# Attention stages of a fused decoder: tokens and keys one unit ahead, values projected in the next group's body, keys of the third cross attention spread in two pieces

## The chip, the cores and the metric

One NeuronCore of a Trainium2 chip runs the whole program. The metric is the device time of one execution in microseconds (us). The engines are TensorE (PE, with its weight loads as PEld), VectorE (DVE), ScalarE (ACT), GpSimd (POOL) and SyncE (SP), which here only issues transfers. Each engine takes its instructions in the order of the program; engines hand work to one another by semaphores, which the kernel writes out by hand.

## The reference, cut to what matters

Twelve layers are added one after another to `x`, 8192 tokens (128 sequences of 64) of 128 features: attention, cross attention and feed forward, four times. The changed stages compute this:

```python
x = x + L0_attn(ln(x))            # L0A: 16 heads of 8, one shared key and value head, rope, causal
x = x + L0_xattn(ctx, ln(x))      # L0X: 8 heads of 16, keys and values projected from ctx (256 wide)
x = x + L1_xattn(ctx, ln(x))      # L1X: 8 heads of 16, keys and values are ctx itself, no projection
x = x + L1_ffn(ln(x))             # L1F: 8 experts of 64, two picked, and a shared one of 64
x = x + L2_xattn(ln(x), ctx)      # L2X: 16 heads of 8, keys are ctx's and x's own, 128 in all
x = x + L2_ffn(ln(x))             # L2F: 8 experts of 176, two picked, and a shared one of 352
x = x + L3_attn(ln(x))            # L3A: 16 heads of 8, causal

def attention(q, k, v):           # per sequence and head
    w = softmax(q @ k.T * scale + mask)
    return (w @ v) @ w_out + b_out
def moe(x):                       # L1F, L2F: every expert is computed, weights are zero but for two
    return sum(w[e] * ((silu(x @ wg[e]) * (x @ wu[e])) @ wd[e]) for e in experts) + shared(x)
```

## The kernel before, in words

`x` stays in SBUF. A stage runs over 16 groups of 512 tokens (8 sequences). `woven(ph, i, front)` is the body for group `i` on each engine; it also prepares group `i + 1`, whose semaphores it reaches through `front.at`, and finishes what is left of group `i - 1` through `late`. In front of the first group stands a body with `i` None that only prepares; the last has no `front`.

An attention body runs over units `u` of two sequences: 4 units, or 8 half units in L2X. A unit passes these steps:
- `scores(u)` on TensorE (L1261), in two halves of PSUM banks 2 to 5; it is issued one unit ahead (two in L2X)
- `shifted(u)` on VectorE (L1922): maximum (L1941) and subtraction (L1943) of each half, in L0X and L1X after adding the mask (L1937); it sets `scores_read`
- `Exp` on ScalarE (L889), `sums(u)` on VectorE (L1945 to L1955), normalisation on GpSimd (L668)
- `turn(u)` on TensorE (L1287), the copy `turned(u)` on ScalarE (L877), `values(u)` on TensorE (L1298)
- for the whole group: `heads_out` (L880), `project_out` (L1313) and `add_out` (L1863), which adds to `x`; all of it in the body of the next group, at units 1 and 2

For the group ahead: `norm_stats` and `norm_scale` on VectorE at unit `units - a.lead` and one later (`lead` is 4, in L2X 5), `turn_context`, `turn_tokens` (L1209) with the copies `ctxt_out` and `xnt_out`, `project_keys` and `keys_in`, `project_queries` and `queries_in`, and `spread_keys` (L793). That last one writes each head's keys, masked, into its own columns: 4 activations in L0A and L3A, 2 in L0X and L1X, 16 in L2X (4 heads, own and context keys, two places each). It waits until all scores of the present group are out, and sets `kbd_ready`, for which `scores(0, True)` waits at the end of the body. `project_values` runs in two halves that share the bank `OB` with keys and queries; `v_hold` copies each half out, and `v_out` (L837) spreads the values in the next body at unit 1. In L1X and L2X values also come by transfer, and SP's loop (L618) waits for `v_ready` before it loads the next ones, and then loads the masks.

The order in a queue is the order of the calls. Before, TensorE's body in L0A is: `scores(1)`, `turn(3)` and `values(2)` of the group before; `scores(2)`, `turn(0)`, `values(3)`, `project_out`, `turn_tokens`; `scores(3)`, `project_keys`, `turn(1)`, `values(0)`; `project_queries`, `values(1)`, next `scores(0)`, `turn(2)`, `project_values` twice.

The two mixtures of experts compute tiles of 128 hidden columns, 5 in L1F and 14 in L2F: gate, weights and up products in `tile(f)` (L1432), `silu(f)` on ScalarE (L952), `hidden(f)` on VectorE (L2073: L2086 and L2091), `down(f)` (L1426). Tiles 0 and 1 of the next group are made at the end of the body. The routing of the next group, `route` on VectorE (L1981), is a generator whose steps are dealt out over the tiles by `slots` (L68).

## Time and profile before

| | us |
|---|---|
| median of 3 runs | 7184.51 |
| lowest and highest run | 7166.8, 7193.07 |
| the profiled execution's own time | 7173.45 |
| its span | 7171.6 |
| mean granted clock of TensorE | 0.832 |

The profiled execution lies 11.06 us under the median; 1.85 us of it lie outside the span. Over the span TensorE is busy 5283.0 us, VectorE 4560.8, ScalarE 2724.6 and GpSimd 2115.7. The stages stand in the span about so: L0A from 152, L0X from 637, L1X from 3190, L1F from 3530, L2X from 4323, L2F from 5123, L3A from 5841 to 6324 us. A timeline lists instructions by start and length, neighbours of one line merged with their count; in brackets stands how long the engine had been idle and what released it. A wait says which step came last; only waits on the way to the next group's first scores set the time.

### The profile page before, as it was taken

How to read it: one execution, taken by the hardware profiler on the slowest of the kernel's cores; microseconds unless marked ns; L12 is line 12 of the kernel's file. 1: busy time of each engine (PE TensorE's matmuls, PEld its weight loads, DVE VectorE, ACT ScalarE, POOL GpSimd, SP SyncE). 2: the span in 40 equal slices, each digit the busy share in tenths (PEclk: the TensorE clock that was granted, in tenths of full speed). 3: DMA queues.
4: the chain of work that ended last, by engine and by line, in shares of the span. 5: the costliest groups of instructions: out<-in, count | busy, mean ns of one | idle time of the engine just before them, and what ended most of it. 6: DMA issues, size and time to landing. Idle time of an engine off the chain costs nothing.

```text
span 7171.6 us, 100996 instructions
## 1 busy us (share of the span) xinstructions
PE 5283.0 (74%) x32744; PEld 2887.2 (40%) x32744; DVE 4560.8 (64%) x9523; ACT 2724.6 (38%) x4375; POOL 2115.7 (30%) x1754
## 2 busy tenths in 40 slices
PE   0877776399677777766677776777799988765696
PEld 0444555255222222224333674544444444443232
DVE  2785555233599899988655567777666657865123
ACT  0444332133365666544333114555333334521232
POOL 0222111463355555542100002333200002311653
PEclk9887766699889998975588878888899988965897
DMA  7000100122100000001100000000000000010124
GB/s 267 0 0 16 31 26 11 42 66 73 33 0 0 0 0 0 0 17 41 25 0 0 0 0 14 12 9 12 3 0 0 0 30 0 0 62 14 52 65 115
DMA packets 182020, 185.45 MB, mean 26 GB/s; under 512 B 33321, under 2 KB 157050, under 8 KB 180868
## 3 DMA queue, kind: packets, MB, share of 16 engines
q1 hardware_dynamic: 163460, 145.93, 6.9%
q0 software_dynamic: 18432, 37.92, 1.6%
q8 instruction: 68, 1.11, 0.1%
q14 instruction: 60, 0.49, 0.0%
HBM read 141.67 MB, written 71.63 MB: 30 GB/s over the span
## 4 chain that ended last, share of the span: by engine, by line
issue 52%; PE 17%; POOL 14%; DVE 10%; SPq 2%; ACT 2%; DMA 1%; POOLq 0%; DVEq 0%; ACTq 0%
POOL work L668 4%; DVE work L2271 3%; POOL work L713 3%; PE banks L1744 3%; PE banks L1747 3%; POOL moe_x L748 3%; PE banks L1755 2%; PE banks L1186 2%; PE banks L1542 2%; PE banks L1604 1%; SPq L554 1%; POOL sel L668 1%; POOL rstd L674 1%; POOL moe_y L762 1%; PE banks L1699 1%
## 5 line engine op out<-in xcount | busy, mean ns | idle before, releaser
L713 POOL TENSOR_TENSOR work<-work 128x512 f32<-128x512 f32 x512 | 712.4, 1393 | 538.4 <-DVE work L2271 406.8
L1604 PE MATMUL banks<-work,squares 128*128 128x512 f32 x1024 | 619.3, 696 | 239.9 <-POOL work L713 237.5
L668 POOL TENSOR_TENSOR work<-work,att_small 128x1024 f32<-128x1024 f32 (+1 forms) x224 | 343.6, 1534 | 1144.1 <-DVE att_small L1955 1144.1
L2488 DVE TENSOR_TENSOR sel<-sel,banks 128x512 f32<-128x512 f32 (+1 forms) x320 | 194.0, 606 | 755.6 <-PE banks L1747 719.1
L674 POOL TENSOR_TENSOR rstd<-vare,power 128x4 f32<-128x4 f32 x144 | 145.0, 1007 | 1789.9 <-DVE vare L1854 1785.3
L877 ACT ACTIVATE work<-banks 128x1024 f32<-128x1024 f32 (+1 forms) x320 | 273.0, 853 | 867.1 <-PE banks L1294 867.1
L1294 PE MATMUL banks<-squares,work 128*128 128x128 f32 x1408 | 279.3, 354 | 301.0 <-POOL work L668 301.0
L1099 ACT ACTIVATE banks<-work,l1w 128x512 f32<-128x512 f32 x512 | 345.9, 688 | 287.8 <-DVE work L2271 285.7
L2086 DVE TENSOR_TENSOR work<-work,banks 128x512 f32<-128x512 f32 (+1 forms) x304 | 208.8, 687 | 359.8 <-ACT work L957 351.2
L1941 DVE TENSOR_REDUCE att_small<-banks 128x8 f32<-128x512 f32 (+1 forms) x512 | 348.8, 681 | 132.0 <-PE banks L1282 131.9
L1604 PEld LDWEIGHTS banks<-work,squares 128*128 128x128 f32 x1024 | 175.8, 206 | 615.0 <-POOL work L713 557.1
L762 POOL DMA_INDIRECT moe_y<-work,block_ids x320 | 307.6, 961 | 389.0 <-DVE work L2474 297.0
L1186 PE MATMUL banks<-squares,work 128*128 128x128 f32 x960 | 196.7, 338 | 303.6 <-DMA work<-moe_x 192.9
L1294 PEld LDWEIGHTS banks<-squares,work 128*128 128x128 f32 x1408 | 213.1, 181 | 430.5 <-POOL work L668 385.5
L957 ACT ACTIVATE work<-banks 128x512 f32<-128x512 f32 (+1 forms) x304 | 181.4, 597 | 455.3 <-PE banks L1447 455.0
L1447 PE MATMUL banks<-xnt,small 128*128 128x512 f32 (+1 forms) x608 | 342.5, 647 | 10.7 <-ACT work L948 10.7
L1186 PE MATMUL banks<-squares,xn 128*128 128x128 f32 x576 | 128.6, 364 | 300.5 <-DVE xn L1859 268.3
L1282 PE MATMUL banks<-work 32*64 32x256 f32 (+1 forms) x4096 | 298.0, 409 | 68.3 <-DVE work L1902 26.1
L1167 ACT ACTIVATE sel<-banks 128x512 f32<-128x512 f32 (+1 forms) x320 | 170.4, 532 | 444.6 <-PE banks L1744 443.6
L1429 PE MATMUL banks<-work,small 128*128 128x512 f32 (+1 forms) x608 | 323.6, 614 | 14.5 <-DVE work L2091 14.5
L2271 DVE TENSOR_TENSOR_SCAN work<-banks,work 128x512 f32<-128x512 f32 x256 | 310.5, 1217 | 35.9 <-ACT banks L1099 33.2
L2271 DVE TENSOR_TENSOR_SCAN work<-banks,big 128x512 f32<-128x512 f32 x256 | 311.6, 1217 | 34.1 <-ACT banks L1099 27.0
(361 smaller groups left out, 12374.5 us busy)
## 6 DMA issues: line engine op xcount, KB each, us to landing
moe_x<-in_blank SPq DMA_DIRECT2D x32, 645.0 KB, 10.1
work<-moe_x SPq DMA_DIRECT2D x64, 258.0 KB
work<-in_ctx SPq DMA_DIRECT2D x32, 512.0 KB, 3.8
moe_y<-in_blank SPq DMA_DIRECT2D x16, 512.0 KB, 9.3
sel<-in_ctx SPq DMA_DIRECT2D x32, 256.0 KB, 4.1
big<-in_ffn_l SPq DMA_DIRECT2D x1, 6144.0 KB, 20.8
big<-in_ffn_l SPq DMA_DIRECT2D x1, 5168.0 KB, 15.1
moe_y<-work,block_ids POOLq DMA_INDIRECT x320, 2.2
```

The costliest lines, as they stand in the source:

```text
L668: eng.tensor_tensor(e, e, over(att_small[:, 2 + u % 2, 0:a.n // a.keys], a.keys), ALU.mult)\
L713: eng.tensor_tensor(wk(16 + s % 2), wk(14 + s % 2), wk(18 + s // 2 % 2), ALU.mult)\
L762: eng.indirect_dma_start(d["moe_y"], bass.IndirectOffsetOnAxis(block_ids[:, j, t:t + 1], 0), block_y[j % 2][:, t * P:(t + 1) * P], None).t ...
L1099: eng.activation(banks[:, MAMBA_DECAY + h, :], wk(8 + h), ACT.Exp, scale=l1w[:, h, 4 + n:5 + n])\
L1186: ins = eng.transpose(dst[:, t * P:(t + 1) * P], src, ident)
L1282: ins = mm(banks[b * SEQ:(b + 1) * SEQ, 2 + g, 0:w], qt[part, s * SEQ:(s + 1) * SEQ], a.keys_of(s)[part], start=ph not in (L0A, L3A), stop ...
L1294: ins = eng.transpose(probs_bank[:, j * P:(j + 1) * P], a.sc[u % 4][:, j * P:(j + 1) * P], ident)
L1429: mm(banks[:, 7, :], wd[0:r, f, :], wk(3 + f % 2)[0:r], start=f == 0, stop=f == tiles - 1).then_inc(S["down_done"].sem, 1)
L1447: mm(banks[0:r, 2 + f % 2, :], wg[:, f * P:f * P + r], xnt[:, :], start=True, stop=True)\
L1604: ins = mm(banks[:, MAMBA_Y + h, :], ident, wk(16 + h), start=n == 0, stop=n == D_STATE - 1)
L1941: link(eng.tensor_reduce(mh, raw, AXX, ALU.max))
L2271: eng.tensor_tensor_scan(wk(14 + h), banks[:, MAMBA_DECAY + h, :], db[st % 2][:, h * 512:(h + 1) * 512], 0.0, ALU.mult, ALU.add).then_inc( ...
```

## The change

- In all attentions `turn_tokens` stands before `values` of the last unit and before `project_out`, and ScalarE copies the tokens before `heads_out` and `v_out`.
- In L0A, L0X and L3A `project_keys` moves from unit 2 to unit 1, before `project_out`; `project_queries` from unit 3 to unit 2. VectorE's `keys_in` moves before `add_out`.
- `project_values` and `v_hold` move from the end of the body into the next body at unit 0: the halves stand around `values(2)` of the group before (in L2X `values(6)`), behind `scores(1)`.
- In L2X ScalarE spreads the keys of heads 0 and 1 before `Exp` of unit 6, and those of heads 2 and 3 after `turned(5)`.
- In L1F and L2F `silu(1)` and `hidden(1)` of the next group move from the end of the body into that group's own body. In L1F the router stands at tile 1, and the steps of the routing are dealt 3, 3, 3 over tiles 1, 2 and 3 (before, 3 and 6 over tiles 2 and 3).

The diff, cut to its core:

```diff
@@ slots
-    route = [2, 2, 2, 3, 3, 3, 3, 3, 3] if ph == L1F else list(range(3, 12))
-    return dict(stats=0, scale=first, turn=first + 1, router=first + 2, route=route, ranks=8,
+    route = [1, 1, 1, 2, 2, 2, 3, 3, 3] if ph == L1F else list(range(3, 12))
+    return dict(stats=0, scale=first, turn=first + 1, router=1 if ph == L1F else first + 2, route=route, ranks=8,
@@ scalar, spread_keys
-                for h in range(a.hq):
+                for h in heads:
...
-                ins.then_inc(S["kbd_ready"].sem, 1)
+                if heads[-1] == a.hq - 1:
+                    ins.then_inc(S["kbd_ready"].sem, 1)
@@ scalar, attend
-                    if front and u == units - a.lead + 3:
+                    if ph == L2X and front and u == units - 2:
                         eng.wait_ge(*at("scores_psum", 2 * units))
-                        spread_keys(a, front)
+                        spread_keys(a, front, (0, 1))
...
-                    if front and u == units - 1 and ph != L1X:
-                        v_hold(a, front, 0)
+                    if u == 0 and late and ph != L1X:
+                        v_hold(a, Front(ph, i, 0), 0)
+                        v_hold(a, Front(ph, i, 0), 1)
+                    if front and u == units - 2:
+                        if ph != L2X:
+                            eng.wait_ge(*at("scores_psum", 2 * units))
+                        spread_keys(a, front, (2, 3) if ph == L2X else None)
...
+                    if front and u == units - a.lead and turns:
+                        ctxt_out(a, front.at, 0)
+                    if front and u == units - a.lead + 1:
+                        if turns == 2:
+                            ctxt_out(a, front.at, 1)
+                        xnt_out(ph, front.at)
                     if u == 1:
                         if late:
                             heads_out(late)
@@ tensor, attend
-                    if front and u == units - a.lead + 2 and ph != L1X:
-                        if ph == L0X:
-                            eng.wait_ge(*at("v_held", 2))
+                    if front and u == units - 3 and ph == L2X:
                         project_keys(a, front.at)
-                    if front and u == units - a.lead + 3 and ph != L1X:
+                    if front and u == units - 2 and ph != L1X:
                         project_queries(a, front.at)
...
+                    if front and u == units - a.lead + 1:
+                        if turns == 2:
+                            turn_context(a, front.at, 1)
+                        if ph in (L0A, L3A):
+                            eng.wait_ge(*at("v_held", 2))
+                        turn_tokens(ph, front.at, turns)
+                    if u == 0 and late and ph != L1X:
+                        project_values(a, at, 0)
...
                     elif late:
                         values(units - 2 + u, late, None)
+                    if u == 0 and late and ph != L1X:
+                        project_values(a, at, 1)
+                    if front and u == units - 3 and ph in (L0A, L0X, L3A):
+                        if ph == L0X:
+                            eng.wait_ge(*at("v_held", 2))
+                        project_keys(a, front.at)
                     if u == 1 and late:
                         project_out(late)
...
-                    if front and u == units - 1 and ph != L1X:
-                        project_values(a, front.at, 0)
-                        project_values(a, front.at, 1)
@@ vector, attend
+                    if front and u == units - 2 and ph != L2X:
+                        keys_in(ph, front.at)
                     if u == 2 and late:
                         add_out(i - 1, late, HEADS)
...
-                    if front and u == units - a.lead + 2:
+                    if front and u == units - 3 and ph == L2X:
                         keys_in(ph, front.at)
@@ vector, feed_forward
-                    if f >= 2:
+                    if f >= 1:
                         hidden(f, at)
...
                     hidden(0, front.at)
-                    eng.wait_ge(*at("down_done", tiles))
-                    hidden(1, front.at)
```

## Rows read from the trace of the kernel before

**Rows 1.** Windows by stage: L0A, L0X, L1F, L2X, L2F; columns start:end, length, engines' busy us.

```profile
155.00:610.00 455.00, 366.36 (x4284) 219.12 (x4284) 337.15 (x617) 212.38 (x300) 126.39 (x74) 0.86 0.00 0
620.00:1165.00 545.00, 389.09 (x3950) 273.29 (x3942) 293.25 (x790) 201.91 (x407) 85.38 (x79) 0.72 0.09 27
...
3500.00:3960.00 460.00, 336.81 (x1067) 149.00 (x1067) 241.92 (x821) 141.50 (x219) 22.31 (x22) 0.80 0.01 2
...
4330.00:5110.00 780.00, 577.09 (x6575) 378.29 (x6576) 601.87 (x1024) 415.89 (x650) 254.22 (x141) 0.86 0.03 10
5130.00:5820.00 690.00, 650.43 (x1839) 296.64 (x1840) 422.04 (x1124) 219.92 (x344) 15.10 (x15) 0.98 0.00 0
```

**Rows 2.** Timeline of POOL: one mark a group (L0A; L1F; L2X), first and last of 15.

```profile
177.02 1.01 POOL L674 TENSOR_TENSOR rstd<-vare,power 128x4 f32<-128x4 f32 x1 [20.80 <-DVE vare L1854]
...
588.19 1.01 POOL L674 TENSOR_TENSOR rstd<-vare,power 128x4 f32<-128x4 f32 x1
...
3557.20 1.01 POOL L674 TENSOR_TENSOR rstd<-vare,power 128x4 f32<-128x4 f32 x1 [24.24 <-DVE vare L1854]
...
3938.89 1.01 POOL L674 TENSOR_TENSOR rstd<-vare,power 128x4 f32<-128x4 f32 x1 [24.17 <-DVE vare L1854]
...
4363.71 1.01 POOL L674 TENSOR_TENSOR rstd<-vare,power 128x4 f32<-128x4 f32 x1
...
5048.19 1.01 POOL L674 TENSOR_TENSOR rstd<-vare,power 128x4 f32<-128x4 f32 x1
```

**Rows 3.** Groups by line and form: GpSimd's normalisation of one unit (busy, mean ns, idle).

```profile
L668 POOL TENSOR_TENSOR work<-work,att_small 128x1024 f32<-128x1024 f32 x128 | 242.9, 1898 | 555.9 <-DVE att_small L1955 555.9
```

**Rows 4.** Timeline of one group of L0A; columns start us, us, engine, line, operation.

```profile
400.24 2.54 ACT L806 ACTIVATE work<-work,headmask 128x512 f32<-128x512 f32 x4
...
409.30 1.09 PE L1250 MATMUL banks<-squares,xnt 128*64 128x128 f32 x16
...
411.38 0.69 DVE L1941 TENSOR_REDUCE att_small<-banks 128x8 f32<-128x512 f32 x1 [1.06 <-PE banks L1282]
...
412.16 1.09 PE L1294 MATMUL banks<-squares,sel 128*128 128x128 f32 x8
...
417.56 1.97 PE L1294 MATMUL banks<-squares,work 128*128 128x128 f32 x8 [1.90 <-POOL work L668]
...
425.79 0.75 DVE L1892 TENSOR_SCALAR work<-banks,cols 128x512 f32<-128x512 f32 x1 [2.39 <-PE banks L1660]
```

**Rows 5.** Timeline of one group of L0X, VectorE's two long waits.

```profile
851.52 0.75 DVE L1888 SCALAR_TENSOR_TENSOR work<-banks,cols,work 128x512 f32<-128x512 f32 x1 [5.62 <-PE banks L1220]
...
868.61 0.42 DVE L1937 TENSOR_TENSOR work<-banks,work 128x256 f32<-128x256 f32 x1 [6.61 <-PE banks L1282]
```

**Rows 6.** Timeline of one group of L1X: spread of values, and the mask.

```profile
3305.08 1.32 ACT L852 ACTIVATE work<-sel,headmask 128x512 f32<-128x512 f32 x2
...
3312.28 0.29 DVE L1876 CAST work<-work 128x256 f32<-128x256 int32 x1 [1.46 <-DMA work<-in_mask_i]
```

**Rows 7.** Timeline of one group of L2X: first key piece, turned probabilities, next S0.

```profile
4721.20 0.61 ACT L806 ACTIVATE sel<-work,headmask 128x384 f32<-128x384 f32 x1
...
4728.52 1.00 ACT L877 ACTIVATE work<-banks 128x1024 f32<-128x1024 f32 x1
...
4732.59 0.69 DVE L1941 TENSOR_REDUCE att_small<-banks 128x4 f32<-128x512 f32 x1 [2.48 <-PE banks L1282]
```

**Rows 8.** Timeline of two groups of L1F: tokens' turn, logits, table load, silu, down.

```profile
3697.46 1.11 PE L1186 MATMUL banks<-squares,xn 128*128 128x128 f32 x4 [3.99 <-DVE xn L1859]
...
3703.25 0.19 DVE L1990 TENSOR_REDUCE rt<-banks 128x4 f32<-128x32 f32 x1 [0.73 <-PE banks L1406]
...
3704.27 1.28 ACT L957 ACT_TABLE_LOAD   x1 [0.34 <-PE banks L1447]
...
3705.57 0.60 ACT L957 ACTIVATE work<-banks 128x512 f32<-128x512 f32 x1
...
3738.40 2.07 PE L1429 MATMUL banks<-work,small 64*128 64x512 f32 x2 [0.95 <-DVE work L2091]
```

More of the change, by code:

```diff
@@ L791, in transposed, with spread_keys @@
                 eng.activation(xnt[:, :], NB, ACT.Copy).then_inc(S["xnt_ready"].sem, 1)
-            def spread_keys(a, front):
+            def spread_keys(a, front, heads=None):
                 at = front.at
                 m = 4 if a.dh == 8 else 10
-                if a.ph != L1X:
+                heads = range(a.hq) if heads is None else heads
+                if a.ph != L1X and heads[0] == 0:
                     eng.wait_ge(*at("kt_ready"))
                 sources = [a.ctxt[:, 0:NT]] if a.ph == L1X else [a.ctxt[:, 0:NT], kt] if a.ph == L2X else [kt]
-                for h in range(a.hq):
+                for h in heads:
                     for k, src in enumerate(sources):
@@ L909, in attend @@
                         eng.wait_ge(*at("xn_moved_on"))
-                    if front and u == units - a.lead and turns:
-                        ctxt_out(a, front.at, 0)
-                    if front and u == units - a.lead + 1:
-                        if turns == 2:
-                            ctxt_out(a, front.at, 1)
-                        xnt_out(ph, front.at)
-                if front:
-                    if ph != L1X:
-                        v_hold(a, front, 1)
-                else:
+                if not front:
                     turned(units - 1, at, late)
@@ L982, in feed_forward @@
                 eng.activation(wk(7), banks[:, 7, :], ACT.Copy).then_inc(S["yt_ready"].sem, 1)
-                if front:
-                    silu(1, front.at)
             def woven(ph, i, front):
@@ L2116, in feed_forward @@
                     hidden(0, front.at)
-                    eng.wait_ge(*at("down_done", tiles))
-                    hidden(1, front.at)
                 add_out(i, at)
```

10 lines of the change are left out of this document (1 added, 9 removed).

## The prediction

> **What bounds the kernel now.** I read the stretches by stage first [rows 1], then the marks at which groups follow one another [rows 2], and last the timelines of one group of each stage that the change touches [rows 4 to 8]. No engine is full in the attention stages: TensorE is busy 366 of 455 us in the first attention, 389 of 545 in the first cross attention, VectorE 337 and 293. So each stage goes by a ring: the shortest round through the engines' queues from one group's first scores to the next group's. TensorE's granted clock is the second thing to see: 0.86, 0.72, 0.80 and 0.86 of full in stages whose engines wait, against 0.98 in the second mixture of experts (L2F), where TensorE is busy 650 of 690 us. The 1.2 GHz level doubles a turn of probabilities, 1.97 against 1.09 us [rows 4], and it follows waits. From the marks, a group takes (588.19-177.02)/14 = 29.4 us in L0A, though the drawn one took 27.3; (5048.19-4363.71)/14 = 48.9 us in L2X; (3938.89-3557.20)/14 = 27.3 us in L1F [rows 2]. Fifteen of the sixteen groups of a stage have a group ahead to prepare, so every price below is multiplied by 15.
>
> **L0A and L3A (27.3 us drawn).** Write S0 for the start of VectorE's first shift of a group. VectorE waits 1.06 us for the second unit's scores, which stood behind the value projections, and 2.39 us for the keys [rows 4]. Both waits go: `project_values` now follows `scores(1)`, and the tokens are turned before `values` and `project_out`. But the projections are not off the path; they enter another ring. In the new order: S0, its unit and the sums, 4.2 us; GpSimd's normalisation, 1.9 [rows 3]; then, in TensorE's queue, turn 1.0, first half of values 1.4 (16 matmuls in 1.09 plus the bias [rows 4]), ScalarE's copy 0.6, second half 1.4, `scores(2)` 1.8, turn 1.0, ScalarE's copy of the turned probabilities and of the tokens 1.0+0.7, keys 1.0, `project_out` 1.1, `scores(3)` 1.8, queries 1.1, turn 1.1, ScalarE's copy 1.0, the spread of keys 2.5 [rows 4], and 1.4 until the scores reach VectorE. Sum 26.4 us with every matmul at full clock. The old ring ran S0, stats, second unit, scaling (13.9 us), then turn, copies, output, tokens, keys, spread: 27.3, of which some 0.9 was the half-rate turn and values after a wait of 1.90 us [rows 4], so 26.4 too. What is late next is thus not VectorE but TensorE's queue: `turn(1)` stands behind `project_out`, `scores(3)` and `project_queries`, and the spread behind that turn's copy. I take 0 for both stages. The bounds are -1.0 a group (no half rate in the new ring) and +2.0 (13.7 us of TensorE's work now lie on it instead of about 9, and a half-rate stretch costs its length again).
>
> **L0X.** VectorE waits 6.61 us for the second unit's scores behind both value projections, and 5.62 us for the keys [rows 5]. The same ring argument, each step at full clock (the projections by twice the matmuls of L0A's, 2.25 us): before, turn 0.6, values 2.25+1.2+2.25, scores and unit 3.1, sums and normalisation 2.1, turn, values, copies and output 4.8, second context turn 1.1, tokens 1.3, keys 2.9, third unit to sums 4.9, normalisation 1.1: 27.6. After: unit and sums 3.6, normalisation and turn 1.7, values 2.25+1.25+2.25, ScalarE's second hold, kept tokens and first context copy 2.4, second context turn, ScalarE's copies, tokens 3.9, keys 2.0, output 2.5, scores 0.5, unit, queries, mask and sums 5.0: 26.7 with rounding. That is -0.9 at full clock; with 11.4 instead of 12.2 us of TensorE's work in the ring, the 0.72 clock adds a little. I take -1.5 a group, -22 us; bounds 0 and -5 (both value projections at full clock).
>
> **L1X.** Nothing is projected here; only the tokens' turn and its copy go ahead of `values`, `heads_out` and `v_out`. ScalarE waits there for TensorE and then copies the tokens before it spreads values. `v_out` (1.32 us [rows 6]) ends 0.9 us later, by one token turn and its hand-over at the low clock. SP is queued behind `v_ready`: two value transfers, then the two masks. VectorE waits for that mask already, 1.46 us [rows 6], so the delay goes straight into the group: +0.9, +13 us. Bounds 0 and +1.2.
>
> **L2X.** The values move as in L0A; from S0 to `add_out` I get 15.5 us against 15.3. The spread of the keys, 16 activations from 4721.20 to 4727.67, is cut in two. `exp(6)` now comes after eight of them (4.0 us, pairs of 0.61 and 0.39 that start 0.8 apart, as heads 2 and 3 take as long), and gets VectorE its sums 1.6 us earlier. But `turned(5)` cannot start before its turn ends, 4728.5, where it starts now [rows 7], and the other eight follow it: `kbd_ready` at 4729.5+4.0 = 4733.5 instead of 4727.7. The next scores wait for it; S0 follows at 4734.7 instead of 4732.59 [rows 7]. That is +2.1; in two other groups of the stage, whose marks lie 49 us apart and not 48, the same sum gives +2.3 and +3.0. With the 0.2 above I take +2.5, +38 us; bounds +1.0 and +3.5.
>
> **L1F and L2F.** `hidden(1)` moves from ahead of `add_out` to behind the scaling, where VectorE waits for TensorE: -0.4. Routing of L1F starts a tile earlier. Let T be the tokens' turn (3697.46). Logits reach VectorE at T+5.8 [rows 8]; in the new order the router follows the tokens' copy, at T+3.6 at half rate (T+2.9 at full), but tile 2 stands behind the router, so its gate comes 2 us later. Working VectorE's queue on from there (softmax and first pick 2.1, `hidden(2)` 1.4 from T+6.3, nine small steps 2.0, `hidden(3)` 1.4, five casts 1.1, `hidden(4)` 1.4) the last down projection starts at T+13.7 instead of T+14.7, tile 0 at T+14.6 instead of 15.75. So -1.6 a group. Half of the groups have a second half-rate stretch at 3738.40, where the down projection takes double [rows 8], after a wait that the new order fills; some of these should go. I take -2.6, -39 us; bounds -1.0 and -3.8. ScalarE's switch from Exp back to Silu now stands ahead of `silu(2)`: the load starts at 3704.27 and the activation at 3705.57, so it costs 1.3 us and no more [rows 8]. The Trainium skill (ScalarE: Activation LUTs, What ACT_TABLE_LOAD costs) puts a drain of 1.38 us on top, 2.66 in all; by that L1F would gain 1.4 us a group less, but the trace shows no such drain. L2F: `hidden(1)` comes behind the statistics, the second tile's weights wait 1.3 us for it, and that lands in the 2 us that TensorE waited for the tokens anyway: 0, bounds -3 and +5 us. The stage's TensorE is full, so an error here would count.
>
> **The sum.** 0 - 22 + 13 + 38 - 39 + 0 = -10 us on the profiled execution's own 7173.45 us, 7163. That execution lies 11 us under the median of the runs, 7184.51, so I forecast 7174 us.
>
> **The rivals.** *The clock comes back.* Denser work in L0X and L1F drops half-rate stretches: L0X -3.5, L1F -3.6 a group, L0A and L3A -0.3. 15*(-3.5-3.6-0.6)+13+38 = -65 us: 7120. For it: the waits of 6.61 and 5.62 us, and the wait before 3738. Against: the new order has waits too, 2.6 us before the last normalised unit is turned in L0A, and two of a good 1 us around the context turns in L0X. *The clock takes more* (the slower end). TensorE's queue becomes the ring of L0A and L3A, and it waits 2.6 us (S0+3.6 to S0+6.2) just ahead of its longest run. It decides if that wait costs the clock in most groups: turn and values double, +1.7 a group, 30 groups, +51; with L0X and L1F at -0.6 and -1.4 (-30), L2X +3.0 (+45) and L1X +13: +79 us, 7263. For it: a wait of 1.90 us stood ahead of the fall in the drawn group [rows 4], and 29.4 against 27.3 shows other groups losing 2 us. Beside it, the Trainium skill (TensorE: Matmul & The Clock Gate, HAM oscillation) says that bursts of matmuls between waits are each thrown back to the low clock; that rule speaks for this rival, and the clock of 0.72 in L0X agrees. *It doesn't do what it says:* the waits only trade places everywhere, L2X and L1X included: 0, 7184.
>
> **How the numbers follow.** The sum's case 0.42, own range 7150 to 7200; clock comes back 0.28; clock takes more 0.23; nothing 0.07. Half a per cent, 36 us, is about what a measurement of this kernel can tell from no change, so faster means under 7149, slower over 7220. The first rival lies in the former but for a little, the slower one in the latter but for a little; the sum's case gives each a little: faster 0.29, same 0.47, slower 0.24. The range 7110 to 7240 takes the sum's case, nothing, and most of the nearer half of each clock case.
>
> **What would show it.** In L0A and L3A VectorE's waits of 1.06 and 2.39 us are gone and one of 3 us stands before S0, released by TensorE. In L0X the wait of 6.61 us moves to the third unit, about 4 us, and that for keys shrinks. In L1X the wait for the mask grows by 0.9 us or VectorE's mask steps come that much later in the group. In L2X the wait before `sums(6)` is gone and the one before S0 is 6 us, not 2.48, with ScalarE's spread just before it. In L1F logits come at T+3 to T+4, and marks lie 24 to 25 us apart. The forecast is wrong if L2X doesn't lengthen, if granted clocks of L0A, L0X or L1F move by over 0.05, or if L2F moves at all.

## Result and profile after

| | before | changed |
|---|---|---|
| median, us | 7188.79 (4 runs, 7166.8 to 7195.52) | 7098.67 (4 runs, 7093.95 to 7108.85) |
| ratio | | 0.9888, 95% interval 0.9868 to 0.9907 |
| profiled execution, span | 7173.45, 7171.6 | 7099.57, 7097.8 |
| mean granted clock | 0.832 | 0.826 |

The change makes the kernel 1.1% faster: 90 us by the medians, 74 us by the profiled executions. I had forecast 7174 us, range 7110 to 7240: the sign was open, the most likely case was "no change", and the time lies 11 us below the range. Of my cases "the clock comes back" (7120 us) is the nearest, and the granted clock did not come back: 0.826 against 0.832.

Where the time went is read from GpSimd's marks, one a group. The table has the mean distance of 14 neighbours (second mark to last), and what a stage changes by in 15 groups:

| stage | before | changed | 15 groups | my term |
|---|---|---|---|---|
| L0A | 29.37 | 27.26 | -32 | 0 |
| L0X | 32.65 | 30.08 | -39 | -22 |
| L1X | 21.21 | 22.06 | +13 | +13 |
| L1F | 27.26 | 25.74 | -23 | -39 |
| L2X | 48.89 | 51.17 | +34 | +38 |
| L2F | 43.29 | 43.42 | +2 | 0 |
| L3A | 28.65 | 27.37 | -19 | 0 |

They sum to -64 us of the 74 by which the spans differ; the rest lies at the seams of the stages and in stages that were not changed (L0F with L1A -4 us, L2A +4).

First the stretches by stage of the changed kernel, which answer to [rows 1] (start:end, length, busy time of PE, PEld, DVE, ACT, POOL, granted clock, DMA share, GB/s): L0A, L0X, L1F, L2X, L3A.

```profile
155.00:580.00 425.00, 361.01 (x4296) 208.76 (x4296) 339.00 (x618) 211.96 (x302) 127.95 (x75) 0.87 0.00 0
585.00:1095.00 510.00, 379.26 (x4006) 248.74 (x4004) 298.08 (x796) 205.72 (x411) 86.89 (x81) 0.75 0.10 29
...
3440.00:3875.00 435.00, 333.54 (x1053) 154.76 (x1043) 240.16 (x819) 141.68 (x220) 22.31 (x22) 0.81 0.01 1
...
4245.00:5057.00 812.00, 620.69 (x6571) 402.37 (x6571) 599.90 (x1021) 418.27 (x650) 253.06 (x141) 0.83 0.03 10
...
5818.00:6240.00 422.00, 363.11 (x4443) 213.38 (x4441) 344.91 (x617) 215.72 (x308) 131.95 (x76) 0.84 0.00 0
```

TensorE is busy 0.85 of L0A (361.01 of 425 us) at a clock of 0.87, where it was 0.81 and 0.86; in L0X the clock is 0.75 instead of 0.72, in L2X 0.83 instead of 0.86, in L3A 0.84 instead of 0.87 (351.74 of 440 us busy before). The clock alone explains neither gain nor loss: L3A lost clock and gained time.

Then the marks, first and last of 15, of L0A, L1F and L2X, which answer to [rows 2].

```profile
176.50 1.01 POOL L674 TENSOR_TENSOR rstd<-vare,power 128x4 f32<-128x4 f32 x1 [20.80 <-DVE vare L1857]
...
558.19 1.01 POOL L674 TENSOR_TENSOR rstd<-vare,power 128x4 f32<-128x4 f32 x1
...
3492.75 1.01 POOL L674 TENSOR_TENSOR rstd<-vare,power 128x4 f32<-128x4 f32 x1 [21.09 <-DVE vare L1857]
...
3853.11 1.01 POOL L674 TENSOR_TENSOR rstd<-vare,power 128x4 f32<-128x4 f32 x1 [25.72 <-DVE vare L1857]
...
4278.80 1.01 POOL L674 TENSOR_TENSOR rstd<-vare,power 128x4 f32<-128x4 f32 x1
...
4995.20 1.01 POOL L674 TENSOR_TENSOR rstd<-vare,power 128x4 f32<-128x4 f32 x1
```

(558.19-176.50)/14 = 27.3 us in L0A, (3853.11-3492.75)/14 = 25.7 in L1F, (4995.20-4278.80)/14 = 51.2 in L2X.

Next, the timeline of one group of L0A in the changed kernel (start, length, engine, line, operation, idle time before and its releaser), which answers to [rows 4].

```profile
330.28 2.55 ACT L807 ACTIVATE work<-work,headmask 128x512 f32<-128x512 f32 x4
...
333.07 0.61 PE L1277 MATMUL banks<-causal,ident 128*128 128x256 bf16 x2 [1.98 <-ACT work L807]
...
334.81 0.69 DVE L1944 TENSOR_REDUCE att_small<-banks 128x8 f32<-128x512 f32 x1 [3.45 <-PE banks L1282]
...
336.27 1.97 PE L1294 MATMUL banks<-squares,sel 128*128 128x128 f32 x8
...
341.35 1.09 PE L1294 MATMUL banks<-squares,sel 128*128 128x128 f32 x8 [0.70 <-POOL sel L668]
...
342.59 1.09 PE L1250 MATMUL banks<-squares,xnt 128*64 128x128 f32 x16
```

The wait that I forecast stands before S0: VectorE waits 3.45 us for TensorE, behind the spread of the keys (330.28). The half-rate stretch now begins with the scores of that moment (333.07), for which TensorE had itself waited 1.98 us; the turn at 336.27 takes 1.97 us. The next turn (341.35) and the value projections (342.59) run at the 2.4 GHz level. To see all such stretches I took every matmul row of a group and summed by how much it is longer than the shortest row of the same line and count. Before, a drawn group of 27.35 us has 1.36 us of such excess, 7 to 10 us behind its mark, and the nine longer groups (29.9 to 31.6 us) have 2.9 to 7.6 us of it: all of them from 7 to 20 us behind the mark (turn, output, tokens, scores), six also from 25.6 us on (turn, value projections). In the changed kernel nearly every group has 3.1 to 4.4 us of it. On the mean that is about as much as before (3.8 against 4.1 us a group), so **the half-rate time has moved and has hardly shrunk**: two groups of three have it 18.6 to 26 us behind the mark, around the next group's first scores, and these take 26.7 to 26.9 us; in the third it also reaches turn(3) and the value projections, and that one takes 28.4.

In L0X, TensorE's rows of one group before (second half of the value projections, output, and next group's first half):

```profile
933.24 3.19 PE L1250 MATMUL banks<-squares,work 128*64 128x128 f32 x32
...
943.81 3.62 PE L1197 MATMUL banks<-squares,work 128*128 128x128 f32 x16
...
961.78 3.68 PE L1250 MATMUL banks<-squares,work 128*64 128x128 f32 x32
```

and in the changed kernel (first half, second half, output):

```profile
882.88 3.40 PE L1250 MATMUL banks<-squares,work 128*64 128x128 f32 x32
...
887.95 1.97 PE L1250 MATMUL banks<-squares,work 128*64 128x128 f32 x32
...
899.76 1.95 PE L1197 MATMUL banks<-squares,work 128*128 128x128 f32 x16
```

All three ran at half rate before; now only the first half does (3.40 against 1.97). VectorE's waits [rows 5] became 3.68 us before the third unit, as forecast "about 4", and 5.92 us for the keys, where I had said that it shrinks.

In L1X (ScalarE's spread of values, SP's masks, VectorE's first mask step, [rows 6]):

```profile
3214.75 1.32 ACT L854 ACTIVATE work<-sel,headmask 128x512 f32<-128x512 f32 x2
...
3217.76 1.39 SPq L652 DMA_DIRECT2D work<-in_mask_i  x2
...
3221.64 0.29 DVE L1879 CAST work<-work 128x256 f32<-128x256 int32 x1 [1.92 <-DMA work<-in_mask_i]
```

From the mark (3207.16) to the end of `v_out` it is 8.9 us, where it was 8.1 (mark 3298.34, end 3306.40); the masks are issued 0.85 us later, at 10.6 instead of 9.75. This part went as written.

In L1F (tokens' turn, router, gate of tile 2, table load, `hidden(2)`, [rows 8]):

```profile
3674.84 0.71 PEld L1186 LDWEIGHTS banks<-squares,xn 128*128 128x128 f32 x4 [4.51 <-DVE xn L1862]
...
3676.64 1.78 PEld L1409 LDWEIGHTS banks<-gates,work 128*128 128x128 f32 x8 [1.09 <-ACT work L935]
...
3678.37 2.05 PE L1450 MATMUL banks<-xnt,small 128*128 128x512 f32 x2
...
3680.52 1.28 ACT L961 ACT_TABLE_LOAD   x1 [1.28 <-PE banks L1450]
...
3682.45 0.69 DVE L2091 TENSOR_TENSOR work<-work,banks 128x512 f32<-128x512 f32 x1 [1.42 <-ACT work L961]
```

With T = 3674.84, the logits leave TensorE at T+3.7, as forecast. The gate of tile 2 takes 2.05 us at half rate, the load for Silu begins when it has ended (T+5.7), and `hidden(2)` starts at T+7.6.

In L2X (S0, first value projections and values behind it, ScalarE's second hold, VectorE's sums, `add_out`, [rows 7]):

```profile
4663.31 0.69 DVE L1944 TENSOR_REDUCE att_small<-banks 128x4 f32<-128x512 f32 x1 [4.44 <-PE banks L1282]
...
4671.40 1.97 PE L1244 MATMUL banks<-squares,xnt 128*64 128x128 f32 x8
...
4673.30 1.71 PE L1308 MATMUL banks<-work 128*32 128x64 f32 x32
...
4676.07 0.59 ACT L836 ACTIVATE big<-banks 64x512 f32<-64x512 f32 x1 [2.07 <-PE banks L1244]
...
4677.78 1.22 DVE L1955 TENSOR_REDUCE att_small<-work 128x8 f32<-128x1024 f32 x1 [3.73 <-ACT work L891]
...
4681.26 0.69 DVE L1870 TENSOR_TENSOR xs<-xs,banks 128x512 f32 x1 [2.02 <-PE banks L1197]
```

S0 waits 4.4 us for its scores. From S0 to `add_out` there are 18.0 us (4663.31 to 4681.26), where there were 15.3 and my count said 15.5: turn 1.96, first value projections 1.97 and values 1.71 are at half rate. There is a second cause in these rows that my count left out: both holds now stand ahead of `Exp` of unit 1 in ScalarE's queue, and the second (4676.07) waits 2.07 us for its projection. That `Exp` starts 13.4 us behind S0 (4676.69), where it started 8.3 us behind it (4740.93, S0 at 4732.59), and VectorE waits 3.73 us for it, where in the group of [rows 7] it had no such wait.

### The profile page after: what moved, and what is told of

Read it like the earlier page. It is cut to its first block, busy times and chain, and to the rows that moved or that the text cites. A ratio compares the mean times of both kernels' runs of the same rounds, so it can differ in the third digit from the quotient of the medians.

```text
span 7097.8 us, 100979 instructions
## 1 busy us (share of the span) xinstructions
PE 5328.7 (75%) x32742; PEld 2884.3 (41%) x32744; DVE 4557.0 (64%) x9523; ACT 2725.1 (38%) x4375; POOL 2117.2 (30%) x1754
## 4 chain that ended last, share of the span: by engine, by line
issue 42%; PE 27%; POOL 14%; DVE 11%; ACT 2%; SPq 2%; DMA 1%; POOLq 0%; DVEq 0%; ACTq 0%
POOL work L668 4%; DVE work L2273 3%; POOL work L713 3%; PE banks L1747 3%; PE banks L1465 3%; PE banks L1450 3%; PE banks L1750 3%; POOL moe_x L748 3%; PE banks L1432 2%; PE banks L1758 2%; PE banks L1186 2%; PE banks L1545 2%; PE banks L1607 1%; SPq L554 1%; POOL sel L668 1%
## 5 line engine op out<-in xcount | busy, mean ns | idle before, releaser
L1186 PE MATMUL banks<-squares,work 128*128 128x128 f32 x960 | 202.3, 345 | 323.0 <-DMA work<-moe_x 190.3
L1294 PE MATMUL banks<-squares,work 128*128 128x128 f32 x1408 | 232.3, 309 | 203.7 <-POOL work L668 203.6
L1282 PE MATMUL banks<-work 32*64 32x256 f32 (+1 forms) x4096 | 329.9, 440 | 51.1 <-DVE work L1946 18.9
L1450 PE MATMUL banks<-xnt,small 128*128 128x512 f32 (+1 forms) x608 | 334.2, 632 | 17.7 <-ACT work L952 16.8
L1465 PE MATMUL banks<-xnt,small 128*128 128x512 f32 (+1 forms) x608 | 322.8, 612 | 0.0
```

The source lines that it names most:

```text
L1186: ins = eng.transpose(dst[:, t * P:(t + 1) * P], src, ident)
L1282: ins = mm(banks[b * SEQ:(b + 1) * SEQ, 2 + g, 0:w], qt[part, s * SEQ:(s + 1) * SEQ], a.keys_of(s)[part], start=ph not in (L0A, L3A), stop ...
L1450: mm(banks[0:r, 2 + f % 2, :], wg[:, f * P:f * P + r], xnt[:, :], start=True, stop=True)\
L1465: mm(banks[0:r, 4 + f % 2, :], wu[:, f * P:f * P + r], up_in, start=True, stop=True)\
```

## Experiments

Two theories stood at first. **Clock:** my rings are right at full clock, and what the change does is to move half-rate stretches. **Structure:** the new rings are shorter than I counted. `OLD` stands for the phases whose attention bodies keep the order of before, `OLDF` for the mixtures of experts; an idle product is a matmul into a bank that is free at that point, whose result nobody reads. The only waits that come with them are for a free bank or for what they read: `v_held` in c, in e and in L0X of i, `qt_ready` in L2X of i, `cwt_held` in L1F of i, j and l. The marks of all kernels, mean of 14 distances in us:

| kernel | L0A | L0X | L1X | L1F | L2X | L3A | median or time, ratio to before |
|---|---|---|---|---|---|---|---|
| before | 29.37 | 32.65 | 21.21 | 27.26 | 48.89 | 28.65 | 7188.79 |
| changed | 27.26 | 30.08 | 22.06 | 25.74 | 51.17 | 27.37 | 7098.67, 0.9888 |
| a_old_l1x_l2x | 27.13 | 30.05 | 21.20 | 25.67 | 49.08 | 27.07 | 7047.42, 0.9819 (0.9796 to 0.9843) |
| b_only_l0a_l3a | 27.42 | 33.22 | 21.15 | 27.23 | 48.91 | 27.41 | 7123.19, 0.9925 (0.9900 to 0.9949) |
| c_old_order_filled | 29.48 | 33.34 | 21.20 | 27.31 | 48.91 | 29.86 | 7220.86, 1.0063 (1.0038 to 1.0088) |
| d_new_order_filled | 27.01 | 30.06 | 21.97 | 25.70 | 51.17 | 27.28 | 7091.63, 0.9881 (0.9857 to 0.9905) |
| e_old_order_all_filled | 26.42 | 27.37 | 21.31 | 27.27 | 49.04 | 26.42 | 7014.17, single run |
| f_new_order_all_filled | 26.04 | 28.59 | 22.02 | 25.53 | 51.38 | 25.88 | 7033.30, 0.9790 (0.9774 to 0.9806) |
| g_silu_table_early | 27.46 | 30.06 | 21.97 | 25.81 | 51.33 | 27.40 | 7096.05, 0.9874 (0.9858 to 0.9891) |
| h_parts_apart | 27.12 | 31.69 | 21.26 | 27.32 | 49.29 | 30.16 | 7148.05, single run |
| i_best_of_all | 26.06 | 27.38 | 21.10 | 23.95 | 47.88 | 26.03 | 6926.78, 0.9656 (0.9616 to 0.9696) |
| j_new_l1f_filled | 27.41 | 30.05 | 22.09 | 24.12 | 51.37 | 27.41 | 7069.06, single run |
| l_old_l1f_filled | 29.25 | 32.89 | 21.19 | 26.57 | 49.30 | 29.01 | 7172.60, single run |
| m_parts_apart_2 | 27.50 | 29.06 | 22.05 | 25.63 | 51.17 | 27.29 | 7075.09, single run |

Stages that a kernel leaves alone show how well the marks repeat: with the order of before, L0A came out at 29.25 and 29.37, L0X at 32.65 to 33.34, L3A at 28.65 and 29.01 and L2X at 48.89 to 49.30; with the new order, L0A lay between 27.13 and 27.50. I read a difference as the edit's when it is over 0.7 us in L0X and over half a microsecond elsewhere.

**Do the two losing stages stand alone?**

```diff
+OLD = (L1X, L2X)          # bodies of these two in the order of before
```

> The changed kernel with the bodies of L1X and L2X as before; L0A, L0X, L3A, L1F and L2F keep the change. Theory 1 (the changed kernel's losses lie in these two stages alone, by the mask that waits for v_ready and by the second piece of the keys behind turned(5)): marks of L1X 21.3 us apart again (22.1 with the change), of L2X 48.9 (51.3 with it), the time 32+12 = 44 us under the changed kernel's 7098.7: 7055 us, ratio to before 0.981. Rival (the stages are coupled by their clock or by what stands at their seams, so that the longer groups of L2X bought something elsewhere): under half of the 44 us comes, 7077 us or more.

7047 us, 51 us under the changed kernel. The losses are L1X's and L2X's own, and without them the change is worth 1.8%.

**Do L0A and L3A gain by themselves?**

```diff
+OLD, OLDF = (L0X, L1X, L2X), (L1F, L2F)          # and the old route
```

> The kernel before with the new order in L0A and L3A alone. My forecast for these was 0 us a group; the changed kernel's marks say -2.1 and -1.3 us. Theory 1 (the gain belongs to these two bodies): L0A 27.3 us a group and L3A 27.0, so 31+19 = 50 us under before, 7139 us, ratio 0.993. Rival (the gain in them hangs on what runs ahead of them): L3A stays at 28.2 us or more a group, 7155 us or more.

Both gain alone (27.42, 27.41), the ratio is the forecast one. My 0 for these two was wrong by 50 us.

**Fill one wait of the old order.**

```diff
                     if u >= 1:
+                        # L0A, L3A, u == 1: ahead of turn(0)
+                        eng.wait_ge(*at("v_held", 2))
+                        mm(OB, sq("l0_k"), xnt[:, :], start=True, stop=True)
+                        mm(OB[:, 0:256], sq("l0_k"), xnt[:, 0:256], start=True, stop=True)
                         turn(u - 1, at, late)
```

> The kernel before; only in L0A and L3A TensorE gets two idle products (1.12 and 0.56 us at full clock, written to the bank OB once the held values have left it, and used by nobody) in the wait of 1.90 us ahead of the turn of unit 0. Theory 1 (the old order loses time to half-rate stretches that begin at this wait and lie on its ring; its ring at full clock is the 26.4 us that I worked out): the turn takes 1.09 us instead of 1.97, output, tokens and scores run at full clock, marks of L0A come 26.4 to 27 us apart instead of 29.4, L3A the same instead of 28.2: 60 us under before or more, 7128 us or less. Rival (the clock is beside the point; the new order gains by taking the keys and the value projections off the ring): marks 29 us apart, 7189 us or over.

The turn behind the filled wait runs at full rate, and nothing is gained: 29.48 us in L0A, as the rival had said, and L3A even loses 1.2 us (29.86). TensorE's timeline of one group (turn behind the filled wait; the turn a wait later; first half of the value projections):

```profile
355.57 1.09 PE L1349 MATMUL banks<-squares,work 128*128 128x128 f32 x8 [0.41 <-POOL work L670]
...
370.38 1.97 PE L1349 MATMUL banks<-squares,sel 128*128 128x128 f32 x8 [1.03 <-POOL sel L670]
...
372.71 1.98 PE L1299 MATMUL banks<-squares,xnt 128*64 128x128 f32 x16
```

The half-rate stretch has moved to the turn behind the next two waits (1.52 us for the spread, 1.03 us for the normalisation) and now covers both halves of the value projections, which lie on the old ring. Filling one wait of several only chooses where the stretch falls. As expectation the clock theory missed; its reason held only for the place.

**Fill one wait of the new order.**

```diff
                 def scores(u, next_group=False):
                     if u == 0:
                         eng.wait_ge(*front.at("qt_ready"))
+                        # L0A, L3A: the same two idle products, ahead of the wait for kbd_ready
                         eng.wait_ge(*front.at("kbd_ready"))
```

> The changed kernel; only in L0A and L3A TensorE gets the same two idle products (1.68 us) in the wait of 1.97 us for the spread keys, ahead of the next group's first scores. Theory 1 (the half-rate stretch of the new order begins at this wait, 18.6 to 26 us behind the mark, and is mostly hidden): it goes or shrinks, and the groups fall from 27.3 and 27.0 us to the 26.4 of my sum at full clock, 0.9+0.6 us by 15: 22 us under the changed kernel, 7077 us. Rival 1 (the clock falls at another wait as well): marks as in the changed kernel, 7099 us. Rival 2 (the idle products delay the scores): 0.3 us a group more, 7108 us.

The stretch at 18.6 us behind the mark is gone and one of 1.5 us stands at the mark, behind a wait of 2.5 us for the last normalisation: 27.14 and 27.3 us in nearly all groups. The mean hardly moves (27.01), as the first rival had said. But one group of this run, the one between the two patterns, has no half-rate matmul at all, and it takes 25.81 us: the new ring at full clock. Each 1.5 us of excess at the mark then costs 1.5 us; 3.1 to 3.5 us of it around the first scores cost 0.9 to 1.1.

**Fill the other waits too, in both orders.**

```diff
+# e, old order: L0A, L3A ahead of turn(0) (as in c) and of the next scores(0) (1.68 us each)
+#               L0X ahead of turn(0) and turn(2) (1.12 us each)
+# f, new order: L0A, L3A ahead of the next scores(0) and of the late turn(3) (1.68 us each)
+#               L0X ahead of turn(2) (1.12 us)
```

> The kernel before with idle products (used by nobody) in more of TensorE's waits: in L0A and L3A ahead of the turn of unit 0 and ahead of the next group's first scores (1.68 us each), in L0X ahead of the turns of unit 0 and unit 2 (1.12 us each). With one wait filled the half-rate stretch moved to the next wait. Theory 1 (the order's ring at full clock is the 26.4 us of my sum, the rest is clock): with both filled, stretches in L0A and L3A nearly go, marks 26.4 to 27 us apart; in L0X the two value projections take 2.0 us each instead of 3.68 and 3.19 and the output 1.95 instead of 3.62, marks 34.1 to about 30.2. Rival (a stretch comes once a group whatever is filled): L0A and L3A 29 us or more, L0X 34 us.

> The changed kernel with idle products in L0A and L3A ahead of the next group's first scores and ahead of the late turn of unit 3 (1.68 us each), in L0X ahead of the turn of unit 2 (1.12 us). Theory 1 (the ring at full clock is the 25.8 us of the one group of the run before that had no half-rate matmul): marks of L0A and L3A 25.8 us apart instead of 27.3 and 27.4; in L0X the first value projection takes 2.0 us instead of 3.40, marks 29.4 instead of 30.7. Sum 15*(1.5+1.5+1.3) = 64 us under the changed kernel, 7035 us. Rival (the stretch only moves, to 27.3 us a group as with one wait filled): 7090 us.

Stretches by stage of e, old order: L0A, L0X (columns as above).

```profile
155.00:550.00 395.00, 342.48 (x4238) 196.01 (x4239) 324.51 (x598) 203.77 (x288) 122.36 (x72) 1.00 0.00 0
603.00:1011.00 408.00, 306.78 (x3500) 192.78 (x3500) 261.45 (x717) 178.76 (x367) 73.37 (x71) 0.90 0.12 36
```

and TensorE's rows of e in one group of L0A (turn(0), first half of the value projections) and of L0X (output, both halves):

```profile
394.22 1.09 PE L1360 MATMUL banks<-squares,work 128*128 128x128 f32 x8 [0.41 <-POOL work L671]
...
410.27 1.09 PE L1309 MATMUL banks<-squares,xnt 128*64 128x128 f32 x16
...
830.73 1.95 PE L1256 MATMUL banks<-squares,work 128*128 128x128 f32 x16
...
845.16 2.02 PE L1309 MATMUL banks<-squares,work 128*64 128x128 f32 x32
...
848.86 1.97 PE L1309 MATMUL banks<-squares,work 128*64 128x128 f32 x32
```

L0A goes at 26.43 us in every group but the first two, at a granted clock of 1.00; the sum that I had worked out for the old ring was 26.4. L0X falls from a steady 34.1 us to 27.3, well under the 30.2 that I had expected, with the output in 1.95 instead of 3.62 and the halves in 2.02 and 1.97 us instead of 3.68 and 3.19. That is not yet full clock (0.90): 1.7 us of excess are left in each group. The old order with idle products (3.4 us a group in L0A and L3A, 2.2 in L0X) and no reordering took 7014 us, 84 us less than the changed kernel. In f, the new order goes at 25.82 us in L0A and L3A. So **at full clock the reordering of L0A is worth 0.6 us a group; of its 2.1 us the other 1.5 is what the half-rate stretches cost less in their new place** (29.37-26.43 = 2.94 before, 27.26-25.82 = 1.44 after; e is a single run). In L0X of f groups of 27.7 and 30.3 us alternate: with one wait filled every second group still has the stretch. The groups of 27.7 have no half-rate row at all, and yet are not below the old order's 27.3, which still carries 1.7 us of excess. So no run shows the new order shorter there at full clock; as groups by turns may lend each other time, whether it is longer stays open.

**Which part of the change is it?**

```diff
+# h: L0A, L0X: order of before, but project_values and v_hold in the next body at unit 0
+#    L3A: new order, but project_values and v_hold at the end of the body, as before
+# m: L3A: as L0A in h;  L0X: as L3A in h;  L2X: new order, spread_keys(a, front) whole ahead of Exp(6)
```

> The kernel before with one part of the change in each stage: in L0A and L0X only the value projections and their holds move into the next body (around the values of unit 2); in L3A only tokens, keys and queries go ahead, the value projections stay at the end of the body. Theory A (tokens and keys ahead shorten the ring, since the spread no longer stands late; the projections alone only trade places): L0A stays at 29 us a group, L3A falls from 28.6 to 27.5 us or less, L0X stays near 33 us. Theory B (the projections between the last turn and the first scores are what the half-rate stretch is paid on): L0A falls to 27.5 and L0X to 31, L3A stays at 28.5.

> The changed kernel with three of its parts taken back, one a stage: in L2X all keys are spread in one piece ahead of Exp of unit 6, as before (tokens ahead and value projections in the next body stay); in L3A only the value projections are moved (tokens and keys as before), in L0X only tokens and keys (value projections back at the end of the body). L2X: theory 1 (my forecast: the second piece behind turned(5) costs 2.1 us of the 2.5): marks 49.1 us apart instead of 51.2. Theory 2 (from its trace: from the mark to S0 the group grew by only 0.5 us, from S0 to the mark by 2.7, where the value projections now stand at half rate): 50.6 us or more. L3A: theory B of the earlier run (the moved value projections are the gain): 27.3 us or less; against it: 28.5. L0X: by theory B 33 us or more, by theory A 31.

In L0A and L3A the moved value projections alone give 27.12 and 27.29, all of the gain; tokens and keys ahead without them cost 1.1 to 1.5 us (30.16). The moved projections also show what a place is worth: in L0A of h groups with 1.5 and with 4.6 us of excess alternate, the 3.1 us more standing 20.7 to 27.7 us behind the mark, and both kinds take 27.30 us. In L0X it is the other way round: tokens and keys alone 29.06, projections alone 31.69, both 30.08. A price of a part does not carry from one of these stages to the next, and the parts do not add. In L2X the whole spread gives 51.17, just what the split one gives: the split is worth nothing either way. The split makes S0 come 0.5 to 0.9 us later behind the mark (26.5 to 26.9 against 25.9 to 26.2), and the mark 0.5 us earlier behind S0. The loss of the stage is in the other two moves: from S0 to the mark 25.1 us in m, against 22.0 to 24.1 before. How it divides between the half rate and ScalarE's holds ahead of `Exp` is not shown: no run has L2X in the new order with its waits filled.

**L1F.**

```diff
 # g: behind logits(), in L1F
+                            eng.activation(spark[:, :], headmask[:, 0:1], ACT.Silu)
 # j (new order) and l (order of before): ahead of the wait for xn_ready in turn_tokens, L1F
+                        eng.wait_ge(*at("cwt_held"))
+                        for _ in range(3):
+                            mm(NB, wg[:, 0:P], xnt[:, :], start=True, stop=True)
```

> The changed kernel; in L1F ScalarE computes one idle Silu of 128 numbers right behind the routing's Exp, so that the table for Silu is loaded while ScalarE waits for the gate of tile 2 (idle for 1.28 us there). Theory 1 (the step that failed in L1F is hidden(2), which I had at T+6.3 and which comes at T+7.6, because the table load of 1.28 us starts only when the gate is there and stands in the ring): hidden(2) at T+6.5, marks of L1F 24.6 us apart instead of 25.7, 17 us under the changed kernel, 7082 us. Rival (something else ends last there, the half-rate gate and down of tile 1 and 2): marks 25.7, 7099 us.

> The changed kernel, in L1F with three idle products (3.06 us) in TensorE's wait of 3.68 us for the normalised tokens. Theory 1 (the half-rate stretch that starts at the tokens' turn, 2.8 to 4.4 us a group, lies on L1F's ring): turn, router, gate and up of tile 2 at full clock, marks 22.5 to 23.6 us apart instead of 25.7; the early table then is what is left to gain, about 1 us. Rival (the routing on VectorE sets the ring and hides the stretch): 25 us or more.

> The kernel before, in L1F with the same three idle products in its wait of 3.99 us. Together with the run before it gives what the reordering of L1F is worth at full clock, which I had forecast as -1.6 us a group. Theory 1 (that working was right but for the table load and the clock): marks 23.5 to 24.5 us apart instead of 25.2 and 29.4 by turns, 1 us more than in the new order. Rival (the new order gains by its structure and not by its clock): marks 2 us or more above the new order's.

The timeline of g (tokens' turn, early load, then `hidden(2)` in two steps):

```profile
3669.24 1.02 PE L1246 MATMUL banks<-squares,xn 128*128 128x128 f32 x4 [3.68 <-DVE xn L1991]
...
3673.56 1.28 ACT L1034 ACT_TABLE_LOAD   x1
...
3675.57 0.69 DVE L2246 TENSOR_TENSOR work<-work,banks 128x512 f32<-128x512 f32 x1 [0.25 <-ACT work L1014]
...
3676.80 0.69 DVE L2251 TENSOR_TENSOR work<-work,banks 128x512 f32<-128x512 f32 x1 [0.54 <-PE banks L1594]
```

With T = 3669.24 the load runs at T+4.3 beside the gate, and `hidden(2)` starts at T+6.3, the very time of my forecast, instead of T+7.6. Yet the marks stay at 25.81: its second step waits 0.54 us for the half-rate up product of the same tile, and the stretches come as before. The late load was a true error of my working, and not what set the group. The timeline of j (idle products, tokens' turn, load, `hidden(2)`):

```profile
3660.45 2.74 PE L1536 MATMUL banks<-xnt,small 128*128 128x512 f32 x6
...
3664.29 0.65 PE L1245 MATMUL banks<-squares,xn 128*128 128x128 f32 x4 [1.10 <-DVE xn L1998]
...
3667.75 1.28 ACT L1013 ACT_TABLE_LOAD   x1 [0.34 <-PE banks L1586]
...
3669.67 0.69 DVE L2253 TENSOR_TENSOR work<-work,banks 128x512 f32<-128x512 f32 x1 [0.47 <-ACT work L1013]
```

With the wait filled the tokens' turn takes 0.65 us, `hidden(2)` comes at T+5.4, and the groups without a half-rate stretch take 23.16 us. The mean is 24.12, short of the 22.5 to 23.6 that I had expected. In i, with the early table besides, such groups take 22.94: at full clock the load costs 0.2 us. In both a 2.2 to 4.0 us stretch is left in other groups (24.0 and 25.7 us). In l the same products bring the old order to 26.57 us only, outside the 23.5 to 24.5 of my theory and 2.45 us above j, as the rival had said: a stretch of 2.1 to 3.9 us stands in every group, 15.4 us and more behind the mark, behind a wait of 1.53 us that is not filled. A group of l with 2.2 us of excess takes 25.30 us, one of j with as much 24.14, but the two stretches stand in different places. That 1.2 us is thus an estimate of what the reordering of L1F is worth, against my 1.6; at full clock no run shows it.

**Put together.**

```diff
+OLD = (L0X, L1X, L2X)
+# L0A, L3A as f; L0X as e; L1F as j with the early table of g
+# L2X: ahead of turn(5), behind qt_ready of the next group, two idle products (2.24 us)
```

> Put together: L0A and L3A in the new order with the idle products of f; L0X in the old order with those of e; L1X and L2X in the old order, in L2X also two idle products (2.24 us) in the wait of 4.12 us ahead of the turn of unit 5; L1F in the new order with three idle products (3.06 us) in the wait of 3.68 us for the tokens, and the early table of g. Theory 1 (each stage is worth what its ring is at full clock): marks of L0A and L3A 25.8, L0X 27.4, L1X 21.2, L1F 22 to 23.5, L2X 47 us apart; against before 53+42+79+65+30 = 269 us less, 6915 us, ratio 0.963. Rival (in L1F and L2X the stretch moves to the next wait, as it did with one wait filled in L0A): L1F 25.5, L2X 49, 6990 us.

6926.78 us, ratio 0.9656 (0.9616 to 0.9696), the fastest of all: 172 us under the changed kernel. Stretches of L0A, L0X, L1F, L2X and L3A:

```profile
155.00:540.00 385.00, 339.81 (x4153) 193.78 (x4153) 319.85 (x592) 199.74 (x284) 120.50 (x70) 1.00 0.00 0
595.00:1005.00 410.00, 309.16 (x3500) 194.59 (x3500) 261.67 (x722) 179.00 (x368) 73.66 (x71) 0.89 0.12 35
3420.00:3780.00 360.00, 321.94 (x913) 139.73 (x913) 214.37 (x725) 128.11 (x211) 14.10 (x14) 0.94 0.00 0
4165.00:4900.00 735.00, 542.30 (x6511) 337.33 (x6513) 586.83 (x1001) 402.90 (x626) 250.77 (x140) 0.96 0.04 11
5640.00:6025.00 385.00, 339.43 (x4153) 193.57 (x4153) 319.85 (x592) 201.02 (x285) 120.37 (x71) 0.95 0.02 11
```

TensorE is granted 1.00, 0.89, 0.94, 0.96 and 0.95 of its clock where [rows 1] had 0.86, 0.72, 0.80 and 0.86. L2X fell to 47.88, not to 47, and L1F to 23.95, so my 6915 was 12 us short.

## Why the prediction was wrong, point by point

**L0A and L3A, the term that failed.** "I take 0 for both stages", with bounds of -1.0 and +2.0; measured -2.1 and -1.3, 51 us of the miss in 30 groups. The sum for the old ring was good: 26.4, measured 26.43 in e. The one for the new ring was not: I wrote 26.4, but its terms as they stand add up to 26.0, and d and f measured 25.8. The order is worth 0.6 us at full clock, and most of that is this slip. The larger step that failed is that I compared two rings at full clock in a stage that does not run at full clock. The row for it was on the table: 29.4 us by the marks [rows 2] against 26.4 by the ring is 3 us of clock a group, more than any edit. I used it only as an argument for a rival, and then priced a half-rate stretch at "its length again" wherever it falls. It costs 1.5 us for 1.5 us of excess on the ring (d), about 1 for 3.3 around the first scores, and nothing for 3.1 in h. That VectorE still has units to work on there and so doesn't wait is my reading; no run tests it. The rival "clock takes more" let the clock fall behind TensorE's wait from S0+3.6 to S0+6.2, at +1.7 a group. In the changed kernel it falls earlier, behind the wait of 1.98 us for the spread (333.07), and that other wait is at most 1.1 us. In d it is 2.5 us, the stretch does stand behind it, and it costs 1.5 us a group: the price was right and the place was not. The sign that I had named, VectorE's wait before S0, came (3.45 us).

**L0X.** -1.5 became -2.6 (steady groups 34.1 to 30.7, -3.4). "That is -0.9 at full clock" and "the 0.72 clock adds a little" are both off. The terms of the new ring add up to 27.35 us, not to 26.7, so that my own numbers gave -0.25; f's groups without a half-rate row take 27.7. And the clock is the large term: at least 6.8 us of the old group's 34.1 (e), and output and second half at full rate alone give 1.7 and 1.2 us of the 3.4. The wait for the keys, which was to shrink, grew to 5.92 us.

**L1X.** +0.9 forecast, +0.85 measured, by the mechanism named.

**L2X: the right number for the wrong reason.** +2.5 forecast, +2.3 measured. I put 2.1 of it on the second piece of the spread and 0.2 on the value projections; m shows 0.0 for the split, so that all of it belongs to the moved tokens and value projections: from S0 to `add_out` 18.0 us and not 15.5. Half-rate rows and the holds ahead of `Exp` both stand there. That the stage's number came out is luck. The wait before S0 is 4.4 to 4.9 us and not 6.

**L1F.** -2.6 forecast as -1.6 of order and -1.0 of clock; measured -1.5. The second stretch did vanish (groups of 29.4 us are gone, as forecast). The light groups were to fall from 25.2 to 23.6 and stayed at 25.4, since the first stretch grew from 2.1 to 2.8 us and more, over gate and up of tile 2 and the down product. The step "`hidden(2)` from T+6.3" left out the load of 1.28 us, but g shows that this was not what counted. The load itself costs 1.28 us and the activation starts at once (3667.75 and 3669.04 in j); the Trainium skill (ScalarE: Activation LUTs, What ACT_TABLE_LOAD costs) adds a drain of 1.38 us, which no trace here shows.

**L2F.** 0 forecast, +0.1 us a group in every kernel with the new order (43.37 to 43.44 against 43.28 to 43.29). Most of it is one late group at the start of the stage (44.58 against 43.29 us); the others differ by 0.04.

**The chances.** "The clock comes back" got 0.28 and "clock takes more" 0.23; both asked whether stretches come or go. What happened was a third thing: the stretches stayed and moved. The Trainium skill (TensorE: Matmul & The Clock Gate, HAM oscillation) says that bursts between waits are thrown back to the low clock again and again; the traces of both kernels agree in L0A, L0X, L1F and L2X (granted 0.72 to 0.87), and e, f and i, whose waits in L0A are filled, are granted 1.00 there. I took it as speaking for the slower end, though it holds for the old order as much: there it cost 2.9 us a group in L0A, in the new order 1.4.

## What to carry to other kernels

Work out the ring at full clock, and set the measured marks beside it before pricing any edit: where they differ by more than the edit is worth, the question is where the half-rate stretch will fall, and only on the ring did it cost its length here. If short waits cost TensorE its clock in a loop, idle products in all of these waits are worth trying before a reordering; here they gave the old order 2.4% (a single run against its own runs of before, 7185.20), where the reordering gave 1.1%; in L0A and L3A one filled wait of several gave 0.1% or lost 0.6%, while in L1F, in L0X and in the old L2X one alone took 0.7 to 1.6 us off a group (l, j, f, i). The same part of a change can be the whole gain in one stage and the smaller part in its neighbour, so measure parts stage by stage.

## What the runs showed of the hardware that I had not expected

- Half-rate stretches lock to the loop. L0A before runs through 27.35 us four times, then 31.6, 29.9, 31.5, 30.0; in the changed kernel 26.9, 26.7, 28.4 repeat; L1F before alternates 25.2 and 29.4. A drawn group is thus one of several kinds, and mine (27.3) was the fastest of four.
- In L0A of e and i, where the waits of 1.5 to 2.5 us are filled, the granted clock is 1.00 over 395 and 385 us, though waits of 0.4 to 1.1 us are left.
- More work made the program shorter. In L0X 2.2 us of idle products a group take 5.3 us off it on average (32.65 to 27.37).
